# Cross attention on eight cores: unsplit float32 scores on 64 rows, tail keys of two head groups together, orders anew

### What is the reference?

```python
# x: (4, 1024, 256), ctx: (4, 154, 256)
q, k, v = x @ Wq, ctx @ Wk, ctx @ Wv                     # one head, 256 wide
x = softmax(q @ k.T / 16) @ v + x

Qh, Kh, Vh = heads(x @ W_Q), heads(ctx @ W_K), heads(ctx @ W_V)   # 16 heads of 64
scores = Qh @ Kh.T / 8 + triu(-1e9, k=1)                 # (1024, 154)
c = softmax(scores) @ Vh                                 # joined: (1024, 1024)
y = x + c @ W_O
out = (y - mean(y)) * rsqrt(var(y) + 1e-5) * ln_gamma + ln_beta
```

### What does the change do?

Queries and keys of the scores are no longer split: one float32 copy of each, the keys without the zero blocks. A step's scores are four float32 matmuls of 64 rows by 154 columns; the two heads of a pair stand in the two row halves of the array, and a bank now holds the even or the odd heads of a group in place of a pair. In odd groups the heads are laid out in swapped order (`head_of`), and the tail keys of two groups are attended in one run of eight matmuls on tiles of 32 rows by 64 columns. `values_tail` makes its values in that order. Group 3 is attended in one range in place of two. The lists of all engines and the uses of the banks are new; the rounding of parts of the weights moves between engines.

```diff
-RANGES = (((0, NT),), ((0, NT),), ((0, NT),), ((0, 2), (2, NT)))
+RANGES = (((0, NT),), ((0, NT),), ((0, NT),), ((0, NT),))
...
+def head_of(g, q):
+    return q ^ g % 2
...
-        keys = split("keys", [P, PAIRS, 2 * J])
+        keys = sb("keys", [P, PAIRS, J])
-        qT = split("qT", [P, 4, N])
+        qT = sb("qT", [P, PAIRS, N])
...
             def queries_taken(p):                       # scalar; the vector one likewise
                 act.wait_ge(*done("queries", p))
-                if p >= 4:
-                    act.wait_ge(*done("scores", NT * ((p - 4) // 2) + NT - 1, p % 2))
-                copy(qT[0][:, p % 4, :], bank_of("queries", p)[:, :]).then_inc(made["queries_hi"], 1)
+                copy(qT[:, p, :], bank_of("queries", p)[:, :]).then_inc(made["queries_out"], 1)
...
-            def scores(s, pair):
+            def scores(s):
                 g, t = divmod(s, NT)
-                p = 2 * g + pair
                 cols = slice(t * P, (t + 1) * P)
-                free_bank("scores", s, pair)
-                dst = bank_of("scores", s, pair)[:, 0:2 * J]
-                (q_hi, q_lo), (k_hi, k_lo) = qT, keys
-                pe.wait_ge(*done("keys_hi", g))
-                pe.wait_ge(*done("queries_hi", p))
-                pe.matmul(dst, q_hi[:, p % 4, cols], k_hi[:, p, :], start=True, stop=False)
-                pe.wait_ge(*done("keys_lo", g))
-                pe.matmul(dst, q_hi[:, p % 4, cols], k_lo[:, p, :], start=False, stop=False)
-                pe.wait_ge(*done("queries_lo", p))
-                pe.matmul(dst, q_lo[:, p % 4, cols], k_hi[:, p, :], start=False, stop=True)\
-                  .then_inc(made["scores"], 1)
+                for a in range(2):
+                    free_bank("scores", s, a)
+                pe.wait_ge(*done("keys_out", g))
+                for pair in range(2):
+                    p = 2 * g + pair
+                    pe.wait_ge(*done("queries_out", p))
+                    for a in range(2):
+                        last = pe.matmul(bank_of("scores", s, a)[:, pair * J:(pair + 1) * J],
+                                         qT[pair_rows(a), p, cols], keys[pair_rows(a), p, :], start=True, stop=True,
+                                         skip_group_check=True)
+                        if pair == 1:
+                            last.then_inc(made["scores"] if a else even_scored, 1)
...
+            def tails(n):
+                groups = (2 * n, 2 * n + 1)
+                for g in groups:
+                    for pair in range(2):
+                        free_bank("attend", g, 0, pair)
+                pe.wait_ge(*done("values_tail_out"))
+                for g in groups:
+                    if g < SHUFFLED:
+                        pe.wait_ge(moved[move_of(g)], 16 * BLOCKS * BLOCKS)
+                    else:
+                        pe.wait_ge(*done("tail_out", g, 0))
+                for q in range(HG):
+                    part = slice(q * TR, (q + 1) * TR)
+                    for g in groups:
+                        h = head_of(g, q)
+                        pe.matmul(bank_of("attend", g, 0, h // 2)[pair_rows(h % 2), :], v_tail[part, g, :],
+                                  turned(part, g, slice(0, NT), HG), start=True, stop=False, skip_group_check=True)
...
 ORDERS, "tensor", from the middle:
-        scores 11 0, scores 12 1, scores 12 0, attend 0 0, keep 0, scores 13 1, scores 14 1, scores 13 0,
-        project 1 0, keep 1, project 1 2, scores 15 1, project 1 1, project 0 1, scores 14 0, scores 15 0,
-        project 0 0, attend 1 0, turn 12, keep 2, turn 13, project 2 0, project 2 2, project 0 2, project 2 3,
-        project 1 3, project 3 1, turn 14, turn 15, project 3 0, attend 3 0, attend 3 1, attend 2 0,
-        (19 projects)
+        queries 6, scores 10, scores 11, scores 12, scores 13, scores 14, tails 0, attend 0 0, scores 15,
+        attend 1 0, keep 2, keep 0, turn 12, project 1 0, project 0 0, project 2 0, project 2 1, project 0 3,
+        project 1 3, project 1 1, project 3 3, project 3 0, turn 13, turn 14, turn 15, project 2 3, project 0 1,
+        project 3 1, tails 1, attend 2 0, attend 3 0, keep 1, (20 projects)
 "vector" (parts):
-        keys_lo 0 to 3, queries_lo 0 to 7; (no work on wq)
+        queries_out 0, 2, 3, 4, 6, 7, wq_hi 0, wq_hi 2, wq_lo 1, wq_lo 3, values_tail_out, wo_lo 2
```

More of the change, by code:

```diff
@@ L44 @@
     "tensor": """
[L45 to L49, removed]
@@ new lines @@
+        warm, keys0 0, keys0 1, mix 0, mix 1, scores0 0, scores0 1, scores0 3, scores0 2, values0_main,
+        values0_tail, turn0 0, turn0 1, turn0 2, turn0 3, keys 0, y 0, y 1, keys 1, queries 0, queries 1,
+        scores 0, scores 1, scores 2, queries 2, queries 3, scores 3, keys 3, scores 4, scores 5, scores 6,
+        keys 2, queries 5, scores 7, queries 4, values 0, scores 8, values 1, values_tail, scores 9, queries 7,
+        queries 6, scores 10, scores 11, scores 12, scores 13, scores 14, tails 0, attend 0 0, scores 15,
@@ new lines @@
+        attend 1 0, keep 2, keep 0, turn 12, project 1 0, project 0 0, project 2 0, project 2 1, project 0 3,
+        project 1 3, project 1 1, project 3 3, project 3 0, turn 13, turn 14, turn 15, project 2 3, project 0 1,
+        project 3 1, tails 1, attend 2 0, attend 3 0, keep 1, project 5 0, project 4 0, project 4 1,
+        project 5 1, project 7 0, project 6 0, project 6 1, project 7 1, project 7 3, project 6 3, project 4 3,
+        project 5 3, project 3 2, project 1 2, project 4 2, project 6 2, project 2 2, project 7 2, project 0 2,
@@ new lines @@
+        project 5 2""",
+    "scalar": """
+        keys0_out 0, keys0_out 1, mix_out 1, exp0 0, exp0 1, exp0 2, exp0 3, values0_tail_hi, values0_main_hi,
+        turn0_main_hi, turn0_tail_hi, turn0_tail_again, y_hi 0, y_hi 1, keys_out 0, keys_out 1, queries_out 1,
+        wq_hi 3, exp 0 1, exp 1 1, exp 0 0, exp 1 0, exp 2 0, exp 2 1, keys_out 3, exp 3 1, exp 3 0, exp 4 0,
+        keys_out 2, exp 4 1, exp 5 1, exp 5 0, queries_out 5, exp 6 0, exp 6 1, exp 7 0, exp 7 1, push 0 3,
+        exp 8 0, exp 8 1, push 1 1, exp 9 1, exp 9 0, exp 10 1, exp 10 0, exp 11 0, exp 11 1, exp 12 0,
+        exp 12 1, exp 13 1, exp 13 0, exp 14 1, attend_hi 0 0 1, attend_hi 0 0 0, exp 14 0, exp 15 1,
+        attend_hi 1 0 1, attend_hi 1 0 0, exp 15 0, push 2 0, tail_out 3 0, turned_out 15, attend_hi 2 0 1,
+        attend_hi 2 0 0, attend_hi 3 0 1, attend_hi 3 0 0, root_table, deviation 0, deviation 1, deviation 3,
+        deviation 2""",
@@ L86 @@
     "gpsimd": """
-        wq_lo 0, y_lo 0, wq_lo 1, wq_hi 3, wq_lo 3, wq_lo 2, wo_lo 1, norm 0, norm 1, norm 2, norm 3, norm 4,
-        norm 5, norm 6, norm 7, norm 8, norm 9, wo_lo 0, norm 10, norm 11, norm 12, norm 13, norm 14, wo_lo 2,
+        wq_lo 0, wq_hi 1, wo_hi 1, wq_lo 2, wo_lo 1, norm 0, norm 1, norm 2, norm 3, norm 4, norm 5, wo_hi 3,
+        norm 6, norm 7, norm 8, norm 9, wo_hi 0, wo_hi 2, norm 10, norm 11, norm 12, wo_lo 0, norm 13, norm 14,
         norm 15""",
     "sync": """
-        push 0 1, push 0 3, push 0 2, push 1 0, push 1 1, push 1 2, push 2 3, push 2 2, push 2 0, store 0,
@@ L92 @@
-        store 1, store 2, store 3""",
+        push 0 2, push 0 1, push 0 0, push 1 2, push 1 3, push 1 0, push 2 1, push 2 2, push 2 3, store 1,
+        store 3, store 0, store 2""",
 }
 BANK_USERS = (
[L96 to L99, removed]
+    """keys0 0, mix 1, values0_main, y 0, queries 1, scores 1 0, scores 4 0, scores 7 0, scores 9 0, scores 13 0,
@@ L100 @@
     acc 2""",
[3 rows of a table removed]
[L104 to L107, removed]
+    """turn0_tail, scores 0 1, scores 3 1, keys 2, scores 7 1, queries 6, scores 13 1, scores 15 1, attend 3 0 1""",
+    """mix 0, scores0 0, turn0_main, queries 2, scores 5 0, values 1, scores 11 1, attend 0 0 1, acc 0""",
@@ new lines @@
+    """keys0 1, scores0 2, scores 1 1, scores 3 0, queries 5, scores 8 0, scores 9 1, scores 12 1, attend 0 0 0,
+    tail 3 0, attend 3 0 0""",
+    """warm, scores 2 0, scores 4 1, queries 4, scores 8 1, scores 10 0, scores 14 0, turn 12, turn 14, acc 1""",
+    """scores0 1, keys 1, scores 0 0, keys 3, scores 6 0, values_tail, scores 12 0, attend 1 0 1, turn 13,
+    attend 2 0 0""",
+    """values0_tail, y 1, queries 0, queries 3, scores 6 1, queries 7, scores 10 1, attend 1 0 0, turn 15""",
@@ L108 @@
+    """scores0 3, keys 0, scores 2 1, scores 5 1, values 0, scores 11 0, scores 14 1, scores 15 0, attend 2 0 1""",
 )
@@ L168, in takers @@
         "y": lambda m: (("y_add", m),),
-        "keys": lambda g: (("keys_lo", g),), "values": lambda h: (("values_out", h),),
-        "values_tail": lambda: (("values_tail_out",),), "queries": lambda p: (("queries_lo", p),),
-        "scores": lambda s, pair: (("exp", s, pair),),
+        "keys": lambda g: (("keys_out", g),), "values": lambda h: (("values_out", h),),
+        "values_tail": lambda: (("values_tail_out",),), "queries": lambda p: (("queries_out", p),),
```

(108 more changed lines are left out.)

56 lines of the change are left out of this document (19 added, 37 removed), and 3 rows, old and new, of the table BANK_USERS.

### What did one profiled run look like?

One profiled execution on the slowest core, in us unless ns is written; L12 is line 12 of the kernel. 1 busy time (PEld: TensorE's weight loads), 2 busy tenths in 40 slices (PEclk: granted clock), 3 DMA queues, 4 the chain that ended last, 5 costly groups with the idle time before them and its releaser, 6 DMA issues.

```text
span 82.9 us, 1691 instructions; the slowest of 8 cores (81.1 to 82.9 us)
## 1 busy us (share of the span) xinstructions
PE 75.0 (90%) x482; PEld 57.3 (69%) x482; DVE 58.4 (70%) x146; ACT 50.6 (61%) x188; POOL 37.4 (45%) x52
## 2 busy tenths in 40 slices
PE   4979999999999999999699999999999969999700
PEld 4957959896888968887246934993499432799600
DVE  1011487499899999999679899997497225159980
ACT  6002376969899999960599747999911491502110
POOL 4990000065979589626097258748993000000000
PEclk9999999999999999999999999999999999999999
DMA  0999999999530000008545385510548330000141
GB/s 0 287 191 282 337 269 324 289 316 342 176 94 4 0 4 0 0 0 203 168 126 141 77 241 159 132 30 4 134 117 235 75 83 0 0 8 0 41 152 63
DMA packets 5194, 10.59 MB, mean 128 GB/s; under 512 B 1088, under 2 KB 1984, under 8 KB 5184
## 3 DMA queue, kind: packets, MB, share of 16 engines
q1 hardware_dynamic: 4608, 9.49, 39.6%
q10 hardware_dynamic: 576, 0.98, 4.2%
HBM read 6.01 MB, written 0.52 MB: 79 GB/s over the span
## 4 chain that ended last, share of the span: by engine, by line
PE 33%; DVE 21%; ACT 12%; SPq 10%; DMA 9%; issue 8%; ACTq 4%; DVEq 0%
SPq L309 9%; PE bank L860 8%; ACT exps L502 8%; DVE blocks L729 6%; DMA blocks<-packed_dram 6%; DVE neg_max L712 5%; ACTq L309 4%; PE bank L916 3%; DMA pt<-blocks 3%; PE bank L1063 2%; PE bank L1004 2%; ACT qT_hi L420 2%; DVE stats L765 2%; PE bank L998 2%; DVE x_cols L773 2%
## 5 line engine op out<-in xcount | busy, mean ns | idle before, releaser
L502 ACT ACTIVATE exps<-bank,neg_max 128x154 f32<-128x154 f32 x64 | 24.2, 417 | 5.7 <-DVE neg_max L712 5.7
L366 POOL TENSOR_TENSOR probs<-exps,inv_sums 128x512 f32<-128x512 f32 (+1 forms) x32 | 21.8, 708 | 11.4 <-DVE inv_sums L719 11.3
L502 ACT ACTIVATION_READ_ACCUMULATOR exps<-bank,neg_max 128x1 f32 x64 | 15.0, 234 | 0.0
L712 DVE TENSOR_REDUCE neg_max<-bank 128x2 f32<-128x308 f32 x32 | 13.9, 461 | 0.1
L382 POOL TENSOR_TENSOR wq_lo<-wq_raw,wq_hi 128x512 fp32r<-128x512 f32 x4 | 5.2, 1288 | 12.9 <-ACT wq_hi L420 12.8
L1016 PE MATMUL bank<-keys_hi,qT_hi 128*128 128x308 f32 x32 | 10.2, 318 | 0.8 <-ACT exps L502 0.7
L594 DVE TENSOR_TENSOR cT_lo<-bank,cT_hi 128x512 fp32r<-128x512 f32 (+1 forms) x10 | 5.5, 574 | 7.2 <-ACT cT_hi L420 7.2
L729 DVE STREAM_TRANSPOSE blocks<-probs 128x640 f32<-128x640 f32 x12 | 9.9, 824 | 0.0
L1020 PE MATMUL bank<-keys_hi,qT_lo 128*128 128x308 f32 x32 | 9.8, 308 | 0.0
L1018 PE MATMUL bank<-keys_lo,qT_hi 128*128 128x308 f32 x32 | 9.7, 304 | 0.0
L1076 PE MATMUL bank<-wo_hi,cT_hi 128*128 128x256 f32 x32 | 9.3, 291 | 0.0
(11 more groups left out here) (103 smaller groups left out, 152.0 us busy)
## 6 DMA issues: line engine op xcount, KB each, us to landing
pt<-blocks SPq DMA_DIRECT2D x36, 80.0 KB, 2.1
pt<-packed_dram SPq DMA_DIRECT2D x4, 512.0 KB, 10.7
wq_raw<-packed_dram SPq DMA_DIRECT2D x2, 512.0 KB, 11.5
wo_raw<-packed_dram SPq DMA_DIRECT2D x2, 512.0 KB, 14.5
pt<-blocks ACTq DMA_DIRECT2D x12, 80.0 KB, 2.5
blocks<-packed_dram SPq DMA_DIRECT2D x2, 256.0 KB, 5.8
x_cols<-packed_dram SPq DMA_DIRECT2D x2, 256.0 KB, 5.8
out_dram<-yT SPq DMA_DIRECT2D x4, 128.0 KB, 1.9
```

What stands on the lines that cost most here:

```text
L366: last = pool.tensor_tensor(dst, exps[:, s % RING, :, start:start + width], inv_sums[:, t, :].unsqueeze(2).broadcast_to([P, HG, width]), A ...
L502: last = act.activation(exps[:, s % RING, h, :], bank_of("scores", s, pair)[:, a * J:(a + 1) * J], ACT.Exp, bias=neg_max[:, t, h:h + 1], a ...
L712: dve.tensor_reduce(neg_max[:, t, 2 * pair:2 * pair + 2], two, AX.X, ALU.max, negate=True)\
```

### What were the times without the change?

| | |
|---|---|
| time, median of 3 runs | 85.74 us (84.53 to 86.29) |
| profiled execution: time / span of the slowest core | 84.8 us / 82.9 us |
| spans of the eight cores | 81.1 to 82.9 us |
| busy: PE, PEld, DVE, ACT, POOL | 75.0, 57.3, 58.4, 50.6, 37.4 us |
| matmuls of the split scores, 3 lines of 32 | 10.2 + 9.7 + 9.8 us |
| matmuls of the tail keys, L1055 / of the main keys, L1063 | 4.6 / 8.0 us |
| exponentials, first and last start | 25.0 / 58.8 us |

### What did the forecast say?

It took TensorE and VectorE as both nearly full around the scores. About 3 us earlier, less some 1.9 us, plus what TensorE's smaller load returns, made about 1.4 us less: 84.3 us, range 82.0 to 87.0.

### What happened to the run time?

Slower: a run takes 3.3% more time than it did.

| | before | after |
|---|---|---|
| time, median | 85.15 us (84.53 to 86.29, 4 runs) | 88.08 us (87.19 to 88.36, 4 runs) |
| ratio after / before | | 1.033 (95% interval 1.026 to 1.041) |
| profiled execution: time / span of the slowest core | 84.8 / 82.9 us | 87.9 / 86.1 us |
| spans of the eight cores | 81.1 to 82.9 us | 83.2 to 86.1 us |
| granted clock, mean of each core | 0.986 to 1.000 | 0.952 to 0.980 |

The kernel became 3.3% slower. Every engine is busy for less time than before, so something that was not work came in. In the first four experiments some cores, of the kernel before and of the filled one, ran at a mean clock of about 0.91 to 0.93 for reasons outside the kernels; where that matters, cores are compared and not times.

A forecast was written before the change was run, and what follows sets the result against it.

The forecast's parts named there:

- The scores take 0.57 us a step, 4.6 us less in all.: TensorE's score matmuls: two row halves run at once, saving 0.29 us a step from 0.86, over 16 steps.
- Eight tails cost what four did.: TensorE's tail matmuls: four on different rows take 1.09 us together; run four times now, twice afterwards, 2.2 us less.
- Most of TensorE's gain becomes waiting while the scores are made; their pace brings about 2 us and their earlier start about 1.: Score steps: TensorE loses about 6.8 us of work, VectorE little; pace gives about 2 us, earlier first scores about 1.
- The landing of group 2, and the end with it, comes about 3 us earlier.: Last transfer, before at 66.05 + 2.08 us with TensorE waiting 0.62 us for it: about 3 us earlier.
- its strongest counter-case, at 87.6 us: Attend 0 gates group 2's push, so the landing is no earlier and the end moves out 1.9 us; no own chance given.
- Main keys of group 3 behind the landing cost 1.9 us more.: Behind group 2's landing, where only group 2 was attended (1.09 + 1.94 us), group 3's main keys add another 1.9 us.

The follow-up runs named there:

- the first four experiments: Against the changed kernel: unjoined tails of groups 0 and 1, attend 0 behind scores 12 (94.48 us); all tails unjoined (97.20); gap filled (89.05); third buffer for group 2 (87.05).
- the filled one: Changed kernel with 12 useless matmuls behind scores 14, joined tails kept, so TensorE is busy while waiting for group 1; 89.05 us, ratio 1.040 (1.026 to 1.053).

### Why was the prediction wrong?

The prediction said 84.3 us, range 82.0 to 87.0, counted down from a time before of 85.74. It took 88.08 us, 3.3% more than the kernel before (1.026 to 1.041).

**The main cause** is a hole in TensorE's work ahead of attend 0 (the attention of the first group of heads), and the half clock behind it. The change joins the tails (the matmuls of the tail keys) of groups 0 and 1, so that attend 0 waits for group 1's transfers too (landed at 52.55 us), and it gives attend 0 a bank that the scores of step 12 hold until 51.2 us. TensorE stood idle for 1.47 and 2.71 us. Its clock went to 1.2 GHz and stayed there while it was busy again, until about 57.5 us: the eight tails took 2.02 in place of 1.12 us, attend 0's main keys 3.27 in place of 1.94. With the tails of groups 0 and 1 unjoined again and nothing moved, the kernel took 1.021 times the time before; there one core with the full clock took 81.6 us and one with the half clock 84.9 us, with the same wait of 1.39 us. With six useless matmuls in that wait it was at 1.006. So of the 3.3%, about 1.3 went when the waits were no longer joined (four tail matmuls more, and fewer cores that lost the clock, are in that number) and 1.5 when the wait that was left was filled. Each of these ratios is uncertain by 0.6 to 0.8 of a per cent, so the split is rough. That no gain came even then is due to the work behind the last landing, the last point below.

Point by point:

- *The scores take 0.57 us a step, 4.6 us less in all.* The mechanism held, two row halves at once; the size was too good. In a run of three steps one took 0.59 us, alone between other matmuls 0.73, against 0.86 before; added up from the timeline, the sixteen steps took about 10.9 us, 2.9 less and not 4.6. The page "TensorEngine Tiling (Array Packing)" of the Trainium skill, section "Key Properties", says that a change of the tiling mode drains the array; the trace agrees, with 0.14 us more for a step that stands alone.
- *Eight tails cost what four did.* Right: 1.12 us for eight, 1.09 for four.
- *Most of TensorE's gain becomes waiting while the scores are made; their pace brings about 2 us and their earlier start about 1.* Right as far as VectorE: its last transpose of group 2 came 2.7 us earlier, and the first scores 0.9 us (21.30 against 22.23). But the prediction put the waiting at nothing. Four microseconds of it stood in one place and took the clock.
- *The landing of group 2, and the end with it, comes about 3 us earlier.* This is the step that failed. The push of group 2 waited 3.7 us for attend 0, which ended at 57.9 us in place of 51.3, and landed at 68.28 us against 68.13. Nor would an earlier landing alone have moved the end: behind the hole and the half clock TensorE itself was late, on the slowest core it waited 0.8 us for the landing, on six of eight not at all. In the kernel before, too, only three of eight cores waited for it, 0.3 to 0.6 us; the prediction read the slowest one, where it looks like the gate of the end. With a third buffer for group 2's probabilities, so that its push need not wait for attend 0, the time fell by 1.0 us only, to 87.05. The prediction named the gate and gave it to its strongest counter-case, at 87.6 us; it did not look up which bank attend 0 takes, and added neither the hole nor the clock. That 87.6 lies near the measured time is in part luck: the case has the late landing and the longer end right, but not the hole that made both the push and TensorE late.
- *Main keys of group 3 behind the landing cost 1.9 us more.* Right: TensorE needed 12.2 us from there to its last matmul in place of 10.2, on every core, 1.7 of it for these main keys and 0.2 for transposes that now stand there too (the projects behind are 20 in both kernels, not 19 before as the excerpt of the lists says). The slowest core took 0.8 us more behind its last matmul as well (5.4 against 4.6); six of the others did not (4.7, before 4.5 to 4.9). With the tails of groups 0 and 1 unjoined, attend 0 moved ahead of the scores of step 14 onto banks free by then, and no half clock, the tails behind the landing did come 2.9 us earlier, but on that core 17.8 us followed in place of 14.7, and the time was 1.006 (1.001 to 1.011) of the kernel before. So with the main keys of group 3 behind the last landing, the cheaper scores brought no time.

What stays open: the changed kernel itself with the gap filled was only measured with many cores at a mean clock of 0.92; twelve cores at 0.984 or more had a median span of 83.3 us, against 84.75 for the changed kernel. And a kernel with cheap scores and with group 3 attended ahead of the last landing, free of gaps, was not measured; nor were the cheap scores alone in the lists of the kernel before.

### What carries over to other kernels?

When a change makes one engine's work cheaper, look for where the waiting that it makes will stand. Here waits of TensorE of up to 0.7 us left its clock alone, and waiting in one place did not: 4.2 us idle cost another 2.2 us in the matmuls behind it. When two waits are joined into one operation, write down when each of its gates opens (every transfer and every bank, by the last reader of that bank) before pricing what the join saves; here it saved 1.1 us of matmuls at the first join and let everything behind attend 0 wait for the later gate. And with eight cores judged by the slowest, an event that hits only some of them is paid in full. Last, ask what stands behind the last transfer to land: work moved there (2.0 us here) is paid whatever comes earlier.

### What did the runs show of the hardware?

- The fall of the clock is not a fixed answer to a program. In one execution of the kernel with the tails of groups 0 and 1 unjoined, with the same two waits on every core (1.48 and 1.39 us), cores 1, 4 and 5 stayed at 0.986 to 0.991 and took 81.6 to 82.0 us, the other five fell to 0.957 to 0.959 and took 84.0 to 84.9 us. Behind a wait of 2.0 us in another kernel (attend 0 moved ahead of the scores of step 14) cores 0, 2 and 5 fell to the half clock and core 4 did not.
- Once down, the clock stayed at 1.2 GHz for several microseconds of unbroken work: on the slowest core of the changed kernel from about 50.5 to 57.5 us, busy from 52.7 us on.
- Filling a wait with useless matmuls gave most of the time back (1.021 to 1.006), and a filling of 1.5 us still left one core of eight at 0.963.
- Four float32 matmuls on 64 rows by 154 columns, two row halves at once, cost more where other matmuls stand around them: 0.59 us a step in a run of three, 0.73 alone.
- Transfers of 80 KB from SBUF to SBUF cost SyncE 0.51 to 0.60 us each to issue, mostly, and 2.1 us to land; a row of such issues from 34.4 to 50.4 us set when group 1 landed in the changed kernel.
